# Order of ScalarE's and VectorE's queues in the gate and value stage of a quantised feed-forward layer

**Profile.** How to read it: one execution, slowest core, us unless ns; L and a number is a source line. 1 busy time by engine, 2 the same in 40 slices (tenths; PEclk the granted TensorE clock), 3 DMA queues, 4 the chain that set the end, 5 groups by cost and what they waited for, 6 DMA issues and landing times.

```text
span 3404.0 us, 36352 instructions; the slowest of 8 cores (3382.8 to 3404.0 us)
## 1 busy us (share of the span) xinstructions
PE 2795.4 (82%) x12080; PEld 1219.3 (36%) x12080; DVE 2020.9 (59%) x2015; ACT 1485.6 (44%) x1870; POOL 720.8 (21%) x561
## 2 busy tenths in 40 slices
PE   3545421898899889888889888888779999999998
PEld 1112110333334333333333333333334444444443
DVE  3687877766666666666767666677525242333331
ACT  3667754555655555555555555555301001010100
POOL 0000000422222222235555444554100000000000
PEclk8667655999999999999999999999889999999999
DMA  9989896666666666666666666666296242424230
GB/s 317 322 281 317 279 312 223 196 186 186 186 188 190 185 193 193 192 176 199 200 200 204 201 192 191 196 192 194 85 302 204 75 149 75 148 80 143 87 118 25
DMA packets 252234, 645.27 MB, mean 190 GB/s; under 512 B 17872, under 2 KB 148992, under 8 KB 226832
## 3 DMA queue, kind: packets, MB, share of 16 engines
q1 hardware_dynamic: 172944, 522.77, 50.2%
q10 hardware_dynamic: 67584, 67.12, 5.6%
q0 software_dynamic: 11520, 53.05, 4.4%
HBM read 540.63 MB, written 102.24 MB: 189 GB/s over the span
## 4 chain that ended last, share of the span: by engine, by line
PE 37%; DVE 26%; issue 13%; ACT 9%; DMA 9%; POOL 2%; SPq 2%; ACTq 1%; DVEq 1%; POOLq 0%
PE pout L1087 24%; PE pvg L829 11%; DVE wop L732 5%; DMA ring<-wgvt 4%; DVE sg L879 3%; ACT sn L846 3%; DVE sg L866 3%; DVE ub L871 3%; DVE ub L882 3%; DMA ringb<-wgvt 2%; DVE Mx L905 2%; DVE Mx L903 2%; POOL ring L718 1%; ACT wop L722 1%; ACT wa L722 1%
## 5 line engine op out<-in xcount | busy, mean ns | idle before, releaser
L829 PE MATMUL pvg<-q,wop 128*128 128x512 f16 x4096 | 977.0, 388 | 3.5 <-ACT wop L722 3.5
L1087 PE MATMUL pout<-qo,q 128*128 128x512 fp8e4 x4096 | 891.6, 380 | 8.9 <-DMA qo<-qo_sp 8.7
L829 PEld LDWEIGHTS pvg<-q,wop 128*128 128x128 fp8e4 x4096 | 410.4, 100 | 520.1 <-issue 62.8
L1087 PEld LDWEIGHTS pout<-qo,q 128*128 128x128 bf16 x4096 | 401.1, 98 | 497.5 <-issue 18.6
L718 POOL TENSOR_SCALAR ring<-ring,wsc 128x1024 f32<-128x1024 f32 x254 | 423.1, 1673 | 732.8 <-DMA ring<-wgvt 667.4
L829 PE MATMUL pvg<-Ta,wop 128*128 128x512 f16 x1536 | 394.2, 403 | 100.4 <-ACT sn L846 100.4
L829 PE MATMUL pvg<-Tb,wop 128*128 128x512 f16 x1536 | 383.1, 395 | 83.5 <-ACT sn L846 83.5
L871 DVE TENSOR_TENSOR ub<-pvg,sn 128x1024 f32<-128x1024 f32 x128 | 156.8, 1225 | 399.1 <-ACT sn L846 306.3
L1107 ACT ACTIVATE pout<-lnt 128x2048 f32<-128x2048 f32 x16 | 30.1, 1882 | 774.3 <-DVE lnt L1103 722.6
L889 ACT ACTIVATE sg<-sg 128x1024 f32<-128x1024 f32 x128 | 135.2, 1056 | 486.4 <-DVE sg L879 486.4
L1103 DVE SCALAR_TENSOR_TENSOR lnt<-pout,c2c,lnt 128x2048 f32<-128x2048 f32 x16 | 37.6, 2350 | 452.0 <-PE pout L1087 452.0
(11 more groups left out here) (159 smaller groups left out, 2486.1 us busy)
## 6 DMA issues: line engine op xcount, KB each, us to landing
ring<-woutT SPq DMA_DIRECT2D x256, 512.0 KB, 5.5
ring<-wgvt SPq DMA_DIRECT2D x252, 512.0 KB, 5.8
ringb<-wgvt SPq DMA_DIRECT2D x77, 1024.0 KB, 11.7
u_sp<-ub ACTq DMA_DIRECT2D x128, 512.0 KB, 5.7
ust<-u_sp SPq DMA_DIRECT2D x128, 512.0 KB, 5.9
ring<-wgvt SPq DMA_DIRECT2D x51, 1024.0 KB, 11.9
res<-xn POOLq DMA_DIRECT2D x16, 1024.0 KB, 11.1
qo_sp<-qo_t POOLq DMA_DIRECT2D x128, 128.0 KB, 4.9
```

The lines of the kernel that those rows point to most:

```text
L829: t_pr[(n, name)] = pe.do(lambda e, k=k, w=w, m=m, o=o, first=first: e.matmul(o, w[:, k * 128:(k + 1) * 128], m[:, k * TS:(k + 1) * TS], s ...
L1087: t = pe.do(lambda e, j=j, b=b: e.matmul(po_(i)[:, b * TS:(b + 1) * TS], q2[:, (i % 2) * HC * 128 + j * 128:(i % 2) * HC * 128 + (j + 1) * ...
```

**Starting point.**

| | before |
|---|---|
| time, median of 3 runs | 3404.92 us (3401.44 to 3405.4) |
| the profiled execution: time, span of its slowest core | 3405.56 us, 3404.0 us |
| busy: TensorE, VectorE, ScalarE, GpSimd | 82%, 59%, 44%, 21% |
| TensorE, VectorE, ScalarE busy, 1000 to 1400 us | 362, 277, 238 us of 400 |
| TensorE, VectorE, ScalarE busy, 1800 to 2200 us | 355, 282, 225 us of 400 |
| granted clock, same two stretches | 0.97, 0.93 |
| DMA engines busy, same two stretches | 0.65, 0.65 |

**Task.**

```python
def _act_quant(x):
    scale = QB / max(max(abs(x), axis=-1), EPS)
    return clip(round(x * scale), -QB - 1, QB) / scale
def _weight_quant(w):
    scale = 1.0 / max(mean(abs(w)), EPS)
    return clip(round(w * scale), -1.0, 1.0) / scale
h = x * rsqrt(mean(x * x) + EPS) * w_norm
value, gate = split(_act_quant(h) @ _weight_quant(w_gv).T, 2)     # 2 x 8192 wide
u = value * silu(gate)
x = layernorm(x + (x + _act_quant(u) @ _weight_quant(w_out).T))
```

**Modification.** The loop over sets emits the same operations in another order. `through` (silu, or |u| with the store) of a set's first half and `combine` of its second half move into the next set; the gate's `wsums` move from s = 2 to s = 3; one job moves behind the second snap and two behind the third; the two `largest` of a value set move one set later.

```diff
     for n in range(NSET):
         jp, s = divmod(n, 4)
+        products(n, [0])
+        if n >= 1:
+            combine(n - 1, 1)
         if s == 0:
             wsums(jp, VAL)
-        elif s == 2 and jp + 1 < HC // 2:
+        elif s == 3 and jp + 1 < HC // 2:
             wsums(jp + 1, GATE)
-        products(n, [0])
         if n == 0:
             Bop[1] = bsums(1, Tb)
         snap(n, "p1")
-        job(n, 0)
+        if n >= 1:
+            through(n - 1, 0)
         products(n, [1])
         snap(n, "p7")
+        job(n, 0)
         if n >= 1:
             through(n - 1, 1)
+        products(n, [2, 3])
+        snap(n, "u2")
         job(n, 1)
         job(n, 2)
-        products(n, [2, 3])
-        snap(n, "u2")
         job(n, 3)
         if n >= 1 and n % 2 == 0:
-            largest(n - 1, 1)
+            largest(n - 1, 0)
         products(n, [4])
         combine(n, 0)
-        through(n, 0)
+        if n >= 1 and n % 2 == 0:
+            largest(n - 1, 1)
         products(n, [5, 6])
         snap(n, "u4")
-        combine(n, 1)
-        if n % 2:
-            largest(n, 0)
+    combine(NSET - 1, 1)
+    through(NSET - 1, 0)
     through(NSET - 1, 1)
+    largest(NSET - 1, 0)
     largest(NSET - 1, 1)
```

**Estimate beforehand.** TensorE should never wait: its 128 sets need about 1,550 us, with about 290 us of excess. Of that 70 us stay and 220 go, giving 3,185 us from 3,405, range 3,140 to 3,285.

**Effect.** The edit saved 6.1% of the run time.

The changed kernel takes 0.9388 of the time before (95% interval 0.9361 to 0.9415). Against the median of 3404.92 us that is 3197 us; two runs took 3193.81 and 3197.33 us. In the profiled execution of the changed kernel the cores of one die ran at a lower granted clock, so its trace is read on core 1, of the other die: a span of 3195.6 us.

A forecast was written before the change was run, and what follows sets the result against it.

The forecast's parts named there:

- two moves, silu and |u| behind the snap and the block sums spread: In ScalarE's and VectorE's queues: snaps no longer stand behind the late first-half combine; 220 us of TensorE's excess go.
- The excess of about 290 us over 128 full sets: TensorE's stage, 594 to about 2438 us, against about 1,550 us needed; 184 us of the excess are waits for snaps.
- most of what is not waiting follows the waits: TensorE's excess beyond 184 us of waits: mostly slower matmuls right after one, eight taking 3.27 us instead of 1.89.
- the rest of 70 us: Excess expected to stay: about 40 us of waits in crowded gate sets, 30 us for start, drain and late transfers.
- the 32 most crowded gate sets: First gate set of every four, VectorE with sums, two combines, both maxima: 1 to 1.5 us wait each, about 40 us.
- 18 us from the set's start to the addition that lets the snap go: VectorE in the crowded gate set: addition releasing the next set's second snap at 18 us; TensorE needs it at 19.
- The strongest way to slower: Crowded set delays snaps more than the two waits replaced, 7 us per four sets against 6: about 3,440 us; slower 0.05.

**Why the prediction was right.**

The prediction was right: about 3,185 us from 3,405 was forecast, within 3,140 to 3,285, and the change brought a ratio of 0.9388, 3197 us.

**The main cause** of the gain is that ScalarE's copies out of PSUM (the snaps) no longer stand in its queue behind an operation that waits for a late VectorE. Before, VectorE did block sums and a maximum ahead of the gate's first-half combine, silu waited for that combine, and two snaps waited behind silu; TensorE waited 183.9 us for snaps in the stage, and 51.9 us after. The stage shrank from 1844 to 1636 us, the whole of the gain: 132 us are the waits, about 76 us what came with them, matmuls at the lower clock level, many of them right behind a wait. TensorE's busy time in the stage fell from 1646 to 1570 us for the same matmuls (granted clock 0.93 before and 0.99 after, in the second half). Putting silu and |u| of the first half behind the next set's first snap, alone (the maximum of that half moves with it), brought the ratio to 0.9485, 84% of the gain.

**The forecast gave the gain to two moves, silu and |u| behind the snap and the block sums spread; the change holds several remedies that overlap, and the spread is not needed among them.** With silu and |u| alone put back in the changed kernel, the ratio was still 0.9540, 75% of the gain. Spreading the block sums alone gave 0.9721, moving one maximum behind the combine alone 0.9706. The three shares alone add up to 178%: each takes away part of the same wait, silu by no longer blocking the snaps, the other two by letting VectorE end the combine sooner. The combine moved into the next set in the text changes no queue: VectorE's order differs from before only in the sums and the two maxima. What the move of the jobs (the rounding of coming weights) behind the snaps is worth was not tried by itself. A wait of 0.74 us for the snap behind the jobs comes up where the maximum alone was moved. The later maximum and the jobs together, added to the move of silu and |u| with the sums left where they were, took the waits from 82.4 to 33.3 us.

**The excess of about 290 us over 128 full sets** was right: 296 by the stage's own length. So was the reading that most of what is not waiting follows the waits: of 112 us, 76 went with them.

**The term that was mis-sized is the rest of 70 us**, forecast as 1 to 1.5 us of waiting in each of the 32 most crowded gate sets (the first gate set of every four, with block sums, two combines and both maxima on VectorE), about 40 us, and 30 us elsewhere. The stage kept 88 us over its full pace. The crowded sets were named rightly as the place, and the wait is of the predicted kind: VectorE lets the next set's second snap go too late. But up to 1400 us TensorE waited 0.9 us in all; in the second half it waited 50.9 us, mostly 2 to 3 us every four sets. That the sum came within 18 us is in part luck: too much was allowed in the first half and too little in the second. The estimate was 18 us from the set's start to the addition that lets the snap go, against 19 us at which TensorE needs it. In the set read in the first half it was 16.7 us, in the one read in the second 21.4 us. Two things were left out:

- VectorE's durations were taken to be the same over the stage. In the second half GpSimd also rounds the output weights, and VectorE's operations with two SBUF inputs last longer where the two overlap: its work in the crowded set took 15.6 us in the first half and 17.8 us in the second, so the 18 us fit the second half, counted from where VectorE begins. With this rounding left out, the waits in the stage fell from 51.9 to 2.3 us and the time to 3134.54 us, although ScalarE's waits for stores stayed (76 against 69 us).
- The crowded set was reckoned by itself. The sums moved into the set just ahead of it, so in the second half VectorE came to it 3.5 us after its start, behind with the set before: 37.8 us of unbroken work, over three sets of 12.1 us. With the sums back in the gate sets and all else changed, the waits were 33.3 us instead of 51.9 and the ratio 0.9288. Its interval overlaps that of the whole change (0.9184 to 0.9392 against 0.9361 to 0.9415), so a loss of about 1% through the spread is likely and not certain. Alone, the spread helps; in company it does not.

**The strongest way to slower**, that the crowded set's waits would outgrow those removed (7 us in every four sets against 6), did not come: mostly 2 to 3 us in the second half, next to nothing in the first.

**What to carry to other kernels.**

In an in-order queue, an operation that waits for a late engine delays everything behind it: put copies that free or feed TensorE ahead of it, even when the work itself can't be made earlier. Remedies for one wait overlap, so try each alone and each undone before crediting it. When work is moved out of a crowded stretch, look at the neighbours it moves next to: VectorE's queue has to catch up before the next crowded set, not on average.

**What the runs showed of the hardware.**

VectorE's `tensor_tensor` with both inputs in SBUF lasted longer in many cases where it overlapped with GpSimd's work on SBUF. On average from 650 to 1400 us and from 1420 to 2200 us of the changed kernel, the last two of four block sums took 1497 and 2004 ns, the multiplication of the gate 1398 and 1888 ns, the second step of the maximum 886 and 1239 ns. GpSimd was busy 27% of the one window and 57% of the other. The addition that reads PSUM and SBUF took 1225 ns in both. With GpSimd's rounding of the output weights left out, the three fell to 1411, 1355 and 1031 ns (1450 to 2150 us).

Read one by one from 1420 to 2200 us, the second step of the maximum took 0.69 us in all 17 cases with no GpSimd arithmetic beside it, and 1.46 us on average in the 43 with some. Not every overlap costs: the first of the four block sums took about 1.22 us with and without it. And the multiplication of the value sets, also with two SBUF inputs, hardly grew (1225 to 1256 ns); in 50 of its 59 cases no GpSimd arithmetic ran beside it.

The Trainium skill, in "SBUF — State Buffer", section "Who interferes with whom", says that a VectorE instruction with two SBUF inputs contends with a GpSimd instruction that reads SBUF, and that the order of issue decides which of the two blocks. The trace agrees that the operations that grow have two SBUF inputs and that the one with a PSUM input does not grow (1225 ns throughout); who was issued first was not read.

The clock followed the waits: 0.93 granted in the second half before, 0.99 after. With fewer waits each microsecond of waiting removed brought about 1.6 us of time (208 us for 132 us). Short waits cost less beside their own length in these runs: with the second maximum alone moved TensorE waited 133.5 us in 115 waits and was busy 1598 us in the stage; with the block sums alone spread it waited 129.0 us in 62 longer waits and was busy 1614 us.
